# Reordering the middle of a routed mixture-of-experts kernel: group order, shared tail and first loads

## The chip, the cores and the metric

The kernel runs on one core of a Trainium2 chip. The metric is the time of one execution in microseconds (us), as the device measures it; less is better. The number of a run set is the median of its runs.

## The reference

Sixteen blocks of 128 tokens of width 128 (2,048 tokens) pass through two layers, and the input is added at the end:

```python
# layer 1, per block b (x: tokens x 128; fs: 128 x 16, the factor)
h = gelu(x @ W.T + fc_bias + cond[b] + ((x @ fs[b]) / 128 @ fs[b].T) / 16)
# layer 2: 16 experts, each takes its 256 best-scored tokens
scores = sigmoid(h @ gate_w.T)                    # tokens x 16
topk_score, topk_ids = top_k(scores.T, 256)       # per expert
xin = h[topk_ids]                                 # 16 x 256 x 128
eo = (silu(xin @ gw.T + gb) * (xin @ up_w.T + up_b)) @ down_w.T + down_b
out = zeros.at[topk_ids].add(eo * topk_score)     # scatter with addition
shared = (silu(h @ sh_gate.T) * (h @ sh_up.T)) @ sh_down.T
result = x + out + shared
```

The experts' inner width is 512, that of the shared part 256. All is float32.

## The kernel before

The program is written by hand for each engine: SP (loads and stores), PE (TensorE), ACT (ScalarE), DVE (VectorE) and POOL (GpSimd, which issues the indirect DMAs). Each engine runs its own list of instructions strictly in order and waits on semaphores; so the order of the statements in an engine's block is the schedule. No planner is involved.

**Stage 1, layer 1.** DMAs on SP's and ACT's queues bring the factor (`fs_sb`, four parts, lines 226 to 229), the mixing weights with the condition and the bias (`cf_sb[:, 0:C_FIRST]`, line 496, on ACT's queue behind two factor parts), x and the rest. PE forms the low-rank products (`low_rank`, line 291), DVE adds the weights (`weff`, line 679), PE projects (`project`, line 301), ACT applies gelu (`hT`, line 504). `logits` and the sigmoid (line 517) give `score`.

**Stage 2, threshold search.** Each expert's 256th best score is found in 15 steps. In each step DVE counts the scores over two candidates (`hits`, line 740), ACT over a third (`count_third`, line 532), PE sums the counts (`sum_counts`), DVE takes the next candidates. Other work is placed in the gaps of these steps by the lists at the head of the file: blocks of the shared part (`shared_in` and `shared_out` on PE, `shared_read` and `shared_y` on ACT, `shared_mul` on DVE) by `IN_STEPS` and `OUT_STEPS`, and copies of the transposed rows of h (`h_rows` on PE, `copy_rows` on ACT by `ROWS_STEPS`, in the order `ROWS_ORDER`; group 0 is transposed ahead of the search and copied by DVE in steps 0 and 1, line 705). Thirteen of the 16 shared blocks are started and 12 finished in the steps. When all rows are copied, SP writes rows and scores to a table in DRAM (line 256).

**Stage 3, ranks and slots.** DVE marks the chosen scores and scans them (lines 772 to 775), PE turns the counts into offsets (lines 395 and 396), DVE makes each token's slot in its expert's list (line 781), PE transposes the slots (line 402), DVE splits them into two digits (lines 786 to 788). The rest of the shared part is spread over this stage and the next by `shared_next` / `shared_slot` (tile 12's output and tile 13's input behind the offsets, line 397, the others from line 472 on).

**Stage 4, indices.** Experts are taken in the groups of `GROUPS`: expert 0, expert 1, experts 2 and 3, then three groups of four. For a group n DVE makes one-hot digits (`one_hots`, lines 800 to 804), PE multiplies them to a grid (`grid`, line 415), DVE spreads it (`spread_grid`, line 814), PE sums columns (`columns`, line 424), DVE copies the token indices (`indices`, line 823). Grids and columns of all groups use PSUM bank 0. Groups 0 to 3 are done ahead of the experts, groups 4 and 5 within experts 1 and 2. `keep_warm` (line 279) multiplies constants; its product is not used. It stands behind the slots' transposition (6 times) and ahead of expert 0 (10 times).

**Stage 5, experts.** POOL gathers an expert's rows from the table, two indirect DMAs of 128 rows each (`gather`, line 630), and later adds the weighted results to the output with two more (`scatter`, line 640). PE transposes the rows (line 434), ACT and DVE split them and the weights into high and low parts (`x_hi`, `x_lo`, `w_hi`, `w_lo`; lines 586, 839, 513, 721), PE multiplies in three products each (lines 448 to 450), ACT applies silu, DVE the product (line 832), PE the down projection (line 460), DVE the bias (line 847), ACT the mixing score (line 606). The order on POOL is fixed: gathers of experts 0 to 4, a wait until the shared part is in the output, then for each expert its scatter and one or two gathers ahead. A scatter waits until the previous expert's has landed:

```python
            def scatter(e):
                if e:
                    pool.wait_ge(scattered[(e - 1) % Y_N], landed(e - 1, Y_N, 16 * CT))
```

SP stores the shared part plus x in two halves (line 261), the second when all 16 tiles are ready, and from there on loads the weights of later experts.

## Time and profile before

| | us |
|---|---|
| median of 3 runs | 191.84 |
| lowest, highest | 189.89, 192.61 |
| the profiled execution | 190.54 |
| its span, first to last instruction | 188.7 |

| engine | busy in the span, us | share |
|---|---|---|
| PE | 146.8 | 78% |
| PE weight loads | 132.3 | 70% |
| DVE | 112.5 | 60% |
| ACT | 94.0 | 50% |
| POOL | 85.2 | 45% |

The profile is of one execution. Its times count from the span's first instruction; the execution's own time is 1.84 us longer than the span. A busy share is a mean over five stages that have different limits. The granted clock of TensorE is given as a share of full speed (1.0 is 2.4 GHz, 0.5 is 1.2 GHz); its mean here is 0.904. Lines (L640) are those of the kernel before.

### The profile page before, as it was taken

The numbers are of one execution on the slowest core, as the hardware profiler recorded it, in microseconds if no ns is written. First come the engines' busy times: TensorE is split into PE (matmuls) and PEld (weight loads), VectorE is DVE, ScalarE is ACT, GpSimd is POOL, SyncE is SP. The second block draws the span as 40 slices with busy tenths as digits, with TensorE's granted clock in tenths as the row PEclk, the third lists the DMA queues.
The fourth block names the chain that finished last, engine by engine and source line by source line (L and its number), as shares of the span: only waits on it lengthen the run. The fifth ranks groups of instructions, "written<-read, shape, count | busy, mean of one in ns | idle before, by whom it ended". The sixth has DMA issues, their size and how long they took to land.

```text
span 188.7 us, 3351 instructions
## 1 busy us (share of the span) xinstructions
PE 146.8 (78%) x1170; PEld 132.3 (70%) x1172; DVE 112.5 (60%) x329; ACT 94.0 (50%) x252; POOL 85.2 (45%) x68
## 2 busy tenths in 40 slices
PE   8598898799666948899999998877973199879500
PEld 3486787799645733899999998777963199779400
DVE  0332899899876265599977776735664046672300
ACT  3149966566300200576677786635754046754300
POOL 0000000000004475038777887567785888784660
PEclk9999999999885796999999999978999559999955
DMA  3999000008300118048668786954865643333320
GB/s 63 340 410 411 9 2 2 3 0 244 119 0 19 47 40 253 26 168 181 148 148 195 203 218 200 210 132 101 209 151 109 147 40 89 41 51 28 28 17 11
DMA packets 16176, 22.71 MB, mean 120 GB/s; under 512 B 1824, under 2 KB 10784, under 8 KB 16032
## 3 DMA queue, kind: packets, MB, share of 16 engines
q1 hardware_dynamic: 10224, 17.90, 29.3%
q0 software_dynamic: 5632, 4.46, 16.4%
q8 instruction: 9, 0.15, 0.3%
q10 hardware_dynamic: 304, 0.14, 0.3%
q14 instruction: 7, 0.06, 0.1%
HBM read 18.17 MB, written 4.33 MB: 119 GB/s over the span
## 4 chain that ended last, share of the span: by engine, by line
PE 25%; POOL 21%; DVE 19%; issue 19%; DMA 6%; ACT 4%; POOLq 1%; ACTq 1%; DVEq 0%
POOL out L640 15%; POOL rows L630 6%; PE low_banks L460 5%; DVE hits L740 4%; PE low_banks L301 4%; DVE sh_act L715 3%; PE high_banks L448 3%; PE high_banks L450 3%; PE high_banks L449 3%; DMA cf_sb<-in_cf 2%; PE high_banks L279 2%; DMA out<-y,idx 2%; DVE high_is L800 2%; DMA rows<-h_and_scores,idx 2%; DVE low_is L802 2%
## 5 line engine op out<-in xcount | busy, mean ns | idle before, releaser
L630 POOL DMA_INDIRECT rows<-h_and_scores,idx x32 | 33.8, 1057 | 69.6 <-DVE idx L823 60.8
L640 POOL DMA_INDIRECT out<-y,idx x32 | 51.2, 1600 | 28.2 <-DMA out<-y,idx 12.9
L832 DVE SCALAR_TENSOR_TENSOR act<-high_banks,wgu,silu 128x256 f32<-128x256 f32 x64 | 29.5, 482 | 16.6 <-ACT silu L593 15.6
L448 PE MATMUL high_banks<-x_hi,w_hi 128*128 128x256 f32 x128 | 38.6, 302 | 1.0 <-DVE x_lo L839 1.0
L449 PE MATMUL high_banks<-x_lo,w_hi 128*128 128x256 f32 x128 | 37.0, 289 | 0.0
L450 PE MATMUL high_banks<-x_hi,w_lo 128*128 128x256 f32 x128 | 37.0, 289 | 0.0
L593 ACT ACTIVATE silu<-high_banks,wgu 128x256 f32<-128x256 f32 x64 | 28.9, 467 | 10.2 <-PE high_banks L450 8.9
L460 PE MATMUL low_banks<-wd,act 128*128 128x128 f32 x256 | 33.6, 288 | 0.0
L460 PEld LDWEIGHTS low_banks<-wd,act 128*128 128x128 f32 x256 | 32.2, 204 | 0.0
L448 PEld LDWEIGHTS high_banks<-x_hi,w_hi 128*128 128x128 f32 x128 | 25.6, 200 | 1.3 <-DVE x_lo L839 1.2
L449 PEld LDWEIGHTS high_banks<-x_lo,w_hi 128*128 128x128 f32 x128 | 25.4, 199 | 0.0
L450 PEld LDWEIGHTS high_banks<-x_hi,w_lo 128*128 128x128 f32 x128 | 25.3, 198 | 0.0
L721 DVE TENSOR_TENSOR w_lo<-wgu,w_hi 128x512 fp32r<-128x512 f32 x32 | 21.7, 686 | 1.0
L606 ACT ACTIVATE y<-y_raw,weight 128x128 f32<-128x128 f32 x32 | 11.1, 394 | 17.8 <-DVE y_raw L847 16.2
L513 ACT ACTIVATE w_hi<-wgu 128x512 fp32r<-128x512 f32 x32 | 18.4, 623 | 0.0
L434 PE MATMUL low_banks<-cf_sb,rows 128*128 128x128 f32 x32 | 6.9, 299 | 14.4 <-DMA rows<-h_and_scores,idx 14.4
L839 DVE TENSOR_TENSOR x_lo<-low_banks,x_hi 128x256 fp32r<-128x256 f32 x16 | 6.7, 419 | 15.8 <-ACT x_hi L586 15.7
L543 ACT ACTIVATE first<-low_banks 128x128 f32<-128x128 f32 x16 | 4.4, 277 | 21.5 <-PE low_banks L355 21.5
L434 PEld LDWEIGHTS low_banks<-cf_sb,rows 128*128 128x128 f32 x32 | 3.6, 144 | 16.3 <-DMA rows<-h_and_scores,idx 16.0
L355 PE MATMUL low_banks<-sh_sb,sh_act 128*128 128x128 f32 x64 | 12.9, 313 | 0.8 <-DVE sh_act L715 0.7
L355 PEld LDWEIGHTS low_banks<-sh_sb,sh_act 128*128 128x128 f32 x64 | 9.9, 205 | 1.4 <-DVE sh_act L715 1.4
L341 PE MATMUL low_banks<-hT,sh_sb 128*128 128x128 f32 x64 | 9.9, 303 | 0.3 <-DVE sh_act L715 0.3
(114 smaller groups left out, 203.4 us busy)
## 6 DMA issues: line engine op xcount, KB each, us to landing
wgu<-in_wgu SPq DMA_DIRECT2D x16, 516.0 KB, 3.8
wd<-in_wd SPq DMA_DIRECT2D x16, 256.0 KB, 3.8
h_and_scores<-hrow SPq DMA_DIRECT2D x2, 576.0 KB, 4.3
xT_sb<-in_xT SPq DMA_DIRECT2D x4, 256.0 KB, 4.9
db_sb<-in_down_b SPq DMA_DIRECT2D x1, 1024.0 KB, 10.5
out<-first SPq DMA_DIRECT2D x2, 512.0 KB, 4.8
rows<-h_and_scores,idx POOLq DMA_INDIRECT x32, 2.9
out<-y,idx POOLq DMA_INDIRECT x32, 3.5
```

Of the source, the lines that this page charges most:

```text
L355: mm = pe.matmul(bank[2][:, 0:P], sh_act[t % 2][:, c * P:(c + 1) * P], sh_sb[:, S_D + c * P:S_D + (c + 1) * P], start=False, stop=(c == SC ...
L448: pe.matmul(to, w_hi[p][:, w], x_hi[p][:], start=True, stop=False)
L449: pe.matmul(to, w_hi[p][:, w], x_lo[p][:], start=False, stop=False)
L450: mm = pe.matmul(to, w_lo[p][:, w], x_hi[p][:], start=False, stop=True)
L460: mm = pe.matmul(down_banks[:, c, 0:P], act_sb[e % 2][:, f, c * P:(c + 1) * P], wd_sb[e % WD_N][:, f, :], start=(f == 0), stop=(f == FC - 1))
L513: act.activation(w_hi[e % 2][:, n * F:(n + 1) * F], wgu_sb[e % GU_N][:, n * F:(n + 1) * F], ACT.Copy).then_inc(w_hi_ready, 1)
L593: act.activation(silu[:, f, :], bank[4 + f][:, 0:CAP], ACT.Silu, bias=wgu_sb[e % GU_N][:, G_GB + f:G_GB + f + 1]).then_inc(silu_ready, 1)
L606: y = act.activation(y_sb[e % Y_N][:, c, :], y_raw[:, c, :], ACT.Copy, scale=weight[e % 4][:, c:c + 1])
L630: pool.indirect_dma_start(rows[e % ROWS_N][:, c, :], None, table, bass.IndirectOffsetOnAxis(ap=idx[:, e, c:c + 1], axis=0)).then_inc(gathe ...
L640: pool.indirect_dma_start(out.rearrange("b p c -> (b p) c"), bass.IndirectOffsetOnAxis(ap=idx[:, e, c:c + 1], axis=0), y_sb[e % Y_N][:, c, ...
L721: dve.tensor_tensor(w_lo[e % 2][:, n * F:(n + 1) * F], wgu_sb[e % GU_N][:, n * F:(n + 1) * F], w_hi[e % 2][:, n * F:(n + 1) * F], ALU.subt ...
L832: dve.scalar_tensor_tensor(act_sb[e % 2][:, f, :], bank[4 + f][:, CAP:2 * CAP], wgu_sb[e % GU_N][:, G_UB + f:G_UB + f + 1], silu[:, f, :], ...
```

## The change

- **First loads.** On ACT's queue the mixing weights are loaded ahead of the two factor parts.
- **Rows of h.** All four groups of rows are copied by ACT: group 0 in steps 4 and 5 of the search, no longer by DVE in steps 0 and 1. Group 2 is transposed ahead of the search, group 0 within its step 0.
- **Weights of expert 0.** DVE makes the first half of `w_lo[0]` in two pieces of 256 columns in steps 1 and 7 of the search. The second half and the first half of expert 1's follow among the indices, the second half of expert 1's within expert 0.
- **Shared tail.** Tile 13's input goes ahead of the offsets, its multiply behind the slots; tile 12's output stays behind the offsets. Inputs of tiles 14 and 15 and tile 13's output take the place of six warming products behind the slots' transposition. Outputs of tiles 14 and 15 go between the index steps of groups 0 and 1.
- **Index order.** Group 1's one-hots come behind group 0's indices. Group 1 uses PSUM bank 5. Group 3 moves from ahead of the experts into expert 0 (`e < 3` for `e in (1, 2)`), its one-hots stand ahead of expert 0's gated steps. Eight warming products stand ahead of grid 2, six ahead of expert 0.

SP's block changes only in its wait for the rows, POOL's not at all. The diff without its context, with the functions it removes left out:

```diff
-ROWS_STEPS = [1, 1, 2, 3, 10, 11]
-ROWS_ORDER = [2, 1, 3]
-UPPER_STEP = 6
-SLOTS = B - len(OUT_STEPS)
+ROWS_STEPS = [1, 1, 2, 3, 4, 5, 10, 11]
+ROWS_ORDER = [2, 1, 0, 3]
+UPPER_STEP, LOWER_STEPS = 6, [1, 7]
...
+        def index_bank(n):
+
+            return bank[5] if n == 1 else bank[0]
...
-            sp.wait_ge(hrow_first, 1)
-            sp.wait_ge(hrow_ready, 3)
+            sp.wait_ge(hrow_ready, 4)
...
-            h_rows(0)
+            h_rows(ROWS_ORDER[0])
...
-            h_rows(ROWS_ORDER[0])
+            h_rows(ROWS_ORDER[1])
 
             for n in range(STEPS):
                 sum_counts(n)
                 if n < 2:
-                    h_rows(ROWS_ORDER[n + 1])
+                    h_rows(ROWS_ORDER[n + 2])
 
                 if n - 1 in OUT_STEPS:
                     shared_out(OUT_STEPS.index(n - 1), [SC - 1])
                 shared_behind(n, lambda t: shared_out(t, range(SC - 1)), shared_in)
             shared_out(len(OUT_STEPS) - 1, [SC - 1])
+            shared_in(13)
 
             pe.wait_ge(rank_counted, 1)
             pe.matmul(bank[0][:, 8:10], lower, rank_cnt[:, 1:3], start=True, stop=False)
             pe.matmul(bank[0][:, 8:10], ones, rank_cnt[:, 0:2], start=False, stop=True).then_inc(offs_ready, 1)
-            shared_next()
-
-            pe.wait_ge(hrow_ready, 3)
+            shared_out(12)
+
+            pe.wait_ge(hrow_ready, 4)
             pe.wait_ge(slot_ready, 1)
             for h in range(HB):
                 mm = pe.matmul(bank[3][:, h * P:(h + 1) * P], slot[:, h * P:(h + 1) * P], ident16[:],
                                start=True, stop=True)
             mm.then_inc(slotT, 1)
-            keep_warm(6, bank[6])
+            shared_in(14)
+            shared_out(13)
+            shared_in(15)
 
...
-                if n:
-                    pe.wait_ge(idx_ready, n)
+                if n > 1:
+                    pe.wait_ge(idx_ready, n if n > 2 else 1)
...
-                    mm = pe.matmul(bank[0][0:V * size, 0:V * size], high_is[n % 2][:, at], numbered[n % 2][:, at],
...
             pe.wait_ge(tables_ready, 1)
             grid(0)
             columns(0)
+            shared_out(14)
             grid(1)
+            shared_out(15)
             columns(1)
-            shared_next()
+            keep_warm(8)
             grid(2)
-            shared_next()
             columns(2)
-            grid(3)
-            shared_next()
-            columns(3)
             pe.wait_ge(first_ready, B)
-            keep_warm(10, bank[7])
+            keep_warm(6)
             transpose_rows(0)
             for e in range(E):
                 gate_up(e)
-                if e in (1, 2):
+                if e < 3:
                     grid(e + 3)
                 if e + 1 < E:
                     transpose_rows(e + 1)
                 down(e)
-                if e in (1, 2):
+                if e < 3:
                     columns(e + 3)
 
         @block.scalar
         def _(act):
+            act.dma_start(cf_sb[:, 0:C_FIRST], cf[:, 0:C_FIRST]).then_inc(ld_wt, 16)
             for n in range(2, 4):
                 load_fs(act, n)
-            act.dma_start(cf_sb[:, 0:C_FIRST], cf[:, 0:C_FIRST]).then_inc(ld_wt, 16)
...
             shared_behind(STEPS - 1, shared_y, shared_read)
             for n in range(2):
                 upper_weights(1, n)
-            for n in range(SLOTS):
-                shared_slot(n, shared_y, shared_read)
+            shared_read(13)
+            shared_y(12)
+            shared_read(14)
+            shared_y(13)
+            shared_read(15)
+            shared_y(14)
+            shared_y(15)
...
-                if n < 2:
-                    copy_rows(n)
+                if n in LOWER_STEPS:
+
+                    m = LOWER_STEPS.index(n)
+                    dve.wait_ge(w_hi_ready, 1)
+                    part = dve.tensor_tensor(w_lo[0][:, m * CAP:(m + 1) * CAP], wgu_sb[0][:, m * CAP:(m + 1) * CAP],
+                                             w_hi[0][:, m * CAP:(m + 1) * CAP], ALU.subtract)
+                    if m:
+                        part.then_inc(w_lo_ready, 1)
                 if n - 2 in IN_STEPS:
                     shared_mul(IN_STEPS.index(n - 2))
...
             dve.tensor_tensor(slot[:], above[:], equal[:], ALU.add).then_inc(slot_ready, 1)
+            shared_mul(13)
...
             one_hots(0)
-            one_hots(1)
+            shared_mul(14)
             spread_grid(0)
             indices(0)
+            one_hots(1)
+            shared_mul(15)
             spread_grid(1)
             indices(1)
-            shared_mul(B - 3)
             one_hots(2)
+            lower_weights(0, 1)
             spread_grid(2)
-            shared_mul(B - 2)
             indices(2)
-            one_hots(3)
-            spread_grid(3)
-            shared_mul(B - 1)
-            indices(3)
-            for e in range(2):
-                for n in range(2):
-                    lower_weights(e, n)
+            lower_weights(1, 0)
             dve.wait_ge(ld_db, 16)
             lower_rows(0)
+            one_hots(3)
             for e in range(E):
                 gated(e)
-                if e in (1, 2):
+                if e < 3:
                     spread_grid(e + 3)
                 if e + 1 < E:
                     lower_rows(e + 1)
+                if e == 0:
+                    lower_weights(1, 1)
                 if e + 2 < E:
                     lower_weights(e + 2, 0)
                 biased(e)
-                if e in (1, 2):
+                if e < 3:
                     indices(e + 3)
                 if e + 2 < E:
                     lower_weights(e + 2, 1)
```

## Rows read from the trace of the kernel before

**Rows 1.** Page, part 4: the chain that ended last, by line.

```profile
POOL out L640 15%; POOL rows L630 6%; PE low_banks L460 5%; DVE hits L740 4%; PE low_banks L301 4%; DVE sh_act L715 3%; PE high_banks L448 3%; PE high_banks L450 3%; PE high_banks L449 3%; DMA cf_sb<-in_cf 2%; PE high_banks L279 2%; DMA out<-y,idx 2%; DVE high_is L800 2%; DMA rows<-h_and_scores,idx 2%; DVE low_is L802 2%
```

**Rows 2.** Windows: us, each engine's busy us and count, PEclk, DMA share, GB/s.

```profile
47.40:76.00 28.60, 19.50 (x147) 14.38 (x149) 17.16 (x41) 4.32 (x13) 10.73 (x10) 0.76 0.27 80
...
83.20:183.20 100.00, 79.23 (x651) 76.71 (x649) 59.71 (x125) 55.89 (x142) 74.26 (x54) 0.92 0.57 127
```

**Rows 3.** Timeline of POOL: start, duration, what [idle before, releaser].

```profile
58.78 1.14 POOL L630 DMA_INDIRECT rows<-h_and_scores,idx  x1 [58.33 <-DVE idx L823]
...
71.49 1.34 POOL L630 DMA_INDIRECT rows<-h_and_scores,idx  x1 [0.30 <-issue]
...
73.14 0.94 POOL L630 DMA_INDIRECT rows<-h_and_scores,idx  x1 [0.30 <-issue]
...
83.20 1.67 POOL L640 DMA_INDIRECT out<-y,idx  x1 [9.12 <-ACT y L606]
```

**Rows 4.** Page, part 5: count, busy us, mean ns, idle before and releaser.

```profile
L630 POOL DMA_INDIRECT rows<-h_and_scores,idx x32 | 33.8, 1057 | 69.6 <-DVE idx L823 60.8
L640 POOL DMA_INDIRECT out<-y,idx x32 | 51.2, 1600 | 28.2 <-DMA out<-y,idx 12.9
```

**Rows 5.** Waits of POOL, 83 to 189 us: total us, times, longest.

```profile
POOL out L640 <- DMA out<-y,idx: 12.9, 11, 3.0
```

**Rows 6.** Timeline, first products of experts 0 and 1.

```profile
75.98 0.39 PE L448 MATMUL high_banks<-x_hi,w_hi 128*128 128x256 f32 x1 [1.00 <-DVE x_lo L839]
...
80.88 0.36 PE L448 MATMUL high_banks<-x_hi,w_hi 128*128 128x256 f32 x1
```

**Rows 7.** Timeline of the start.

```profile
2.34 0.60 ACTq L496 DMA_DIRECT2D cf_sb<-in_cf  x1
...
6.79 0.23 DVE L674 TENSOR_SCALAR biasT<-cf_sb 128x16 f32<-128x16 f32 x1 [5.56 <-DMA cf_sb<-in_cf]
...
7.67 2.07 PE L301 MATMUL low_banks<-xT_sb,weff 128*128 128x128 f32 x8 [2.15 <-DVE weff L679]
```

**Rows 8.** DMA issues from 2 to 2.2 us: KB each, us to landing.

```profile
xT_sb<-in_xT SPq DMA_DIRECT2D x1, 256.0 KB, 4.4
...
fs_sb<-in_fsT ACTq DMA_DIRECT2D x1, 32.0 KB, 2.4
```

**Rows 9.** Windows, three steps of the threshold search.

```profile
26.00:32.00 6.00, 5.51 (x48) 4.97 (x47) 5.65 (x31) 3.61 (x14) 0.00 (x0) 1.00 0.01 3
```

**Rows 10.** Timeline between ranks and slots.

```profile
50.97 1.92 PE L341 MATMUL high_banks<-hT,sh_sb 128*128 128x128 f32 x8
...
53.13 0.42 DVE L786 TENSOR_SCALAR place_of<-low_banks 128x256 int16<-128x256 f32 x1 [1.79 <-PE low_banks L402]
```

**Rows 11.** Windows of 1 us, behind the ranks.

```profile
49.00:50.00 1.00, 0.25 (x3) 0.25 (x4) 0.97 (x4) 1.00 (x3) 0.00 (x0) 1.00 0.08 23
...
51.00:52.00 1.00, 1.00 (x6) 1.00 (x6) 0.34 (x1) 0.28 (x1) 0.00 (x0) 0.50 0.03 8
```

**Rows 12.** Timeline of the indices and the warming products.

```profile
55.63 0.62 DVE L800 TENSOR_TENSOR high_is<-high,digit 128x256 f16<-128x256 int16 x1
...
57.15 0.27 DVE L814 TENSOR_TENSOR spread<-low_banks,spread_at 16x128 f16<-16x128 f32 x1
...
57.70 0.16 DVE L823 CAST idx<-low_banks 128x2 int32<-128x2 f32 x1 [0.28 <-PE low_banks L424]
...
58.01 0.55 PE L415 MATMUL low_banks<-numbered,high_is 128*16 128x16 f16 x16 [0.34 <-DVE idx L823]
...
71.20 3.56 PE L279 MATMUL high_banks<-const-bfloat16-1.0 128*128 128x512 bf16 x9 [0.59 <-ACT first L543]
```

**Rows 13.** Page, part 5: the subtraction of the weights' high part.

```profile
L721 DVE TENSOR_TENSOR w_lo<-wgu,w_hi 128x512 fp32r<-128x512 f32 x32 | 21.7, 686 | 1.0
```

**Rows 14.** Tile rows, 40 to 90 us, all twelve gathers: issue to landing.

```profile
DMA to landing us min/median/max: 2.5/3.3/4.6
```

**Rows 15.** Timeline of DVE: the index copy within expert 1.

```profile
87.47 0.15 DVE L823 CAST idx<-low_banks 128x8 int32<-128x8 f32 x1
```

More of the change, by code:

```diff
@@ L171, in moe_program @@
         y_ready, h_ready, hrow_T = sem("y_ready"), sem("h_ready"), sem("hrow_T")
-        hrow_ready, hrow_first = sem("hrow_ready"), sem("hrow_first")
+        hrow_ready = sem("hrow_ready")
         logits_ready, score_ready, scoreT, hscore_ready = (
@@ L217, in shared_behind @@
                 finish(OUT_STEPS.index(n))
-        def shared_slot(n, finish, start):
-            if len(OUT_STEPS) + n < B:
-                finish(len(OUT_STEPS) + n)
-            if len(IN_STEPS) + n < B:
-                start(len(IN_STEPS) + n)
         def load_fs(queue, n):
@@ L387, in _ @@
             shared_out(len(OUT_STEPS) - 1, [SC - 1])
-            slot_n = iter(range(SLOTS))
-            def shared_next():
-                shared_slot(next(slot_n), shared_out, shared_in)
+            shared_in(13)
             pe.wait_ge(rank_counted, 1)
@@ L414, in grid @@
                     at = slice(b * V * size, (b + 1) * V * size)
[L415 removed]
+                    mm = pe.matmul(index_bank(n)[0:V * size, 0:V * size], high_is[n % 2][:, at], numbered[n % 2][:, at],
                                    start=(b == 0), stop=(b == B - 1))
@@ L423, in columns @@
                 for e in range(size):
-                    mm = pe.matmul(bank[0][:, 256 + CT * e:256 + CT * (e + 1)],
+                    mm = pe.matmul(index_bank(n)[:, 256 + CT * e:256 + CT * (e + 1)],
                                    spread[0:V * size, e].rearrange("k h v -> k (h v)"), tile_at[size][:],
@@ L545, in copy_rows @@
             def copy_rows(g, blocks):
-                act.wait_ge(hrow_T, 2 + ROWS_ORDER.index(g))
+                act.wait_ge(hrow_T, 1 + ROWS_ORDER.index(g))
                 return act.activation(hrow[:, 4 * g + blocks.start:4 * g + blocks.stop, 0:P],
@@ L700, in _ @@
             dve.tensor_copy(ident16[:], ident)
-            def copy_rows(n):
-                dve.wait_ge(hrow_T, 1)
-                part = dve.tensor_copy(hrow[:, 2 * n:2 * n + 2, 0:P],
-                                       rows_bank[0][:, 2 * n * P:2 * (n + 1) * P].rearrange("p (b o) -> p b o", o=P))
-                if n:
-                    part.then_inc(hrow_first, 1)
             def shared_mul(t):
@@ L814, in spread_grid @@
                 dve.tensor_tensor(spread[0:V * size, 0:size],
-                                  bank[0][0:V * size, 0:V * size].rearrange("k (v e) -> k e v", e=size)[
+                                  index_bank(n)[0:V * size, 0:V * size].rearrange("k (v e) -> k e v", e=size)[
                                       :, :, None, :].broadcast_to(shape),
@@ L822, in indices @@
                 dve.wait_ge(idx_summed, n + 1)
-                dve.tensor_copy(idx[:, at:at + size, :], bank[0][:, 256:256 + CT * size].rearrange(
+                dve.tensor_copy(idx[:, at:at + size, :], index_bank(n)[:, 256:256 + CT * size].rearrange(
                     "p (e c) -> p e c", c=CT)).then_inc(idx_ready, 1)
```

## The prediction

> **What bounds the kernel now.** I read the chain of waits by line first [rows 1]: no engine owns it, but its largest line is POOL's scatters (15%), with POOL's gathers next (6%). So the question is from when on POOL holds it. The busy time by stretch [rows 2] answers that: between 83.2 and 183.2 us POOL is busy 74.3 of 100 us. POOL's timeline [rows 3] has the first gather at 58.78, the tenth at 73.14, then nothing until the first scatter at 83.20, and a 0.30 us issue gap before each indirect DMA. From 83.20 on 32 scatters and 22 gathers are left; with the means of the page [rows 4] they cost 32 x (1.60 + 0.30) + 22 x (1.06 + 0.30) = 91 of those 100 us. Most of the rest is waiting for the previous expert's scatter to land, 12.9 us in 11 waits [rows 5]. That is over 6 us per expert, while expert 0 on TensorE took 4.9 (75.98 to 80.88 [rows 6]). So **the end is the time of the first scatter plus a POOL sequence of 105.5 us** (188.7 - 83.2), and POOL's program is not edited. The change is worth the microseconds by which it moves the scatter at 83.20. What to see in the stretch before it: TensorE is busy 19.5 of 28.6 us at a mean clock of 0.76 [rows 2], and expert 0, whose rows were requested early, starts only at 75.98.
>
> **The start: weights ahead of the factor.** The mixing weights' DMA is issued at 2.34, behind two factor DMAs, and releases VectorE at 6.79; the first projection runs at 7.67 [rows 7]. Issued at 0.74 it lands up to 1.6 us earlier. Late next: the factor, whose last part then starts near 2.0 and at 2.4 us to landing [rows 8] arrives near 4.5, so that with 0.8 us of low-rank products and 0.7 of mixing the weights are ready near 6.1; and the first quarter of x, 4.4 us from its issue at 2.08 [rows 8], at 6.5. The projection moves to about 6.6: **-1.0 us**, between -0.4 (the factor slower by the 0.6 us of an issue) and -1.2 (x's landing is the floor). All up to the end of the threshold search is a chain behind it and shifts with it.
>
> **The threshold search.** VectorE loses two row copies (steps 0 and 1) and gains two subtractions of the same 256 columns (steps 1 and 7, where it has no shared multiply). ScalarE's two copies of 0.38 us more fall in steps 4 and 5; from 26 to 32 us, with such a copy in one step, ScalarE was busy 3.61 of 6 us and VectorE 5.65 [rows 9]: VectorE is the bound and covers them. Net 0, between -0.1 and +0.8 (both copies uncovered).
>
> **From the slots to expert 0's indices.** VectorE has sat idle 1.79 us at 53.13, since 51.34, for the slots' transposition, which stands behind tile 13's shared products, 1.92 us [rows 10]. The change puts these ahead of the rank offsets, where TensorE was busy 0.25 of 1 us [rows 11]. The transposition then follows the slots at once and place_of starts near 51.9: -1.2 us (tile 13's multiply, 0.42, ends by then, beside it). Group 0's one-hots take from 53.13 to 55.63 [rows 10, 12], 2.5 us, so to 54.4. Group 1's (55.63 to 57.15 [rows 12]) no longer stand ahead of spread_grid(0); one multiply of 0.42 does, beside the grid's 0.55. With 0.7 us from the spread to the end of the index copy (57.15 to 57.86), index 0 is ready at 55.7: -2.1. This needs TensorE to be through tile 14's and 15's first products and tile 13's output by 54.5: 2 x 1.0 (half of 1.92) + 0.7 us from 51.8, if at full clock.
>
> **From there to expert 0**, still on the old time axis. Group 1's one-hots and a multiply to 57.6; grid, output 15 and columns: index 1 at 59.0. Group 2's one-hots (1.6, a little over group 1's) and half a set of lower weights (0.69 [rows 13]) to 61.3. TensorE meanwhile runs 8 warming products; nine took 3.56 us at half clock [rows 12], so they end at 60.7 (full) or 62.4 (half). Grid 2, spread and columns: index 2 at 62.0 or 63.5. Group 3 has left this path. Six more warming products (1.3 to 2.6), then 1.2 us from their end to the first expert product, as from 74.76 to 75.98 today. Expert 0 starts at 64.5 to 67.2; I take 65.6, nearest to full clock in the second batch. With the front: **64.6** for 75.98. Its rows don't hold it: its second gather starts near 57. SP's second store of the shared part, and two weight loads behind it on its queue, do move with the last shared tile from 70.8 to about 58, beside the first gathers; but the slowest landing of the first twelve gathers, among them two beside that store today, was 4.6 us [rows 14], so the rows are there by 62.
>
> **What comes back.** Group 3's grid, spread and indices now sit inside expert 0, as group 4's do inside expert 1 today, and the gather of expert 4 stands ahead of the first scatter. Today that gather filled POOL's idle time, and the scatter began 7.22 us after expert 0. In expert 1 today the index copy ends at 87.62 [rows 15], 6.7 us after its start; expert 0 will look like that, since its gated steps then wait for one_hots(3). Then POOL has a pickup of 0.3 and two gathers with their gaps, 2.6: the scatter stands at +9.65; y is ready before. That is +2.4 us. First scatter: 64.6 + 9.65 = 74.25 for 83.20, **-8.95 us**. Expert 0 grows to about 6.4 us, but the second expert's scatter comes up on POOL 2 x 1.90 + 2 x 1.36 = 6.5 us after the first, so y stays ahead by the two gathers.
> What the two gathers cost depends on VectorE beside them: the one at 71.49 took 1.34 us next to subtractions of two SBUF operands, the one at 73.14, with most of it alone, 0.94 [rows 3]. The sum takes the page's mean; the bounds are -0.2 and +0.6 for the pair. The Trainium skill ("SBUF — State Buffer", section Who interferes with whom) says that a VectorE instruction with two SBUF inputs contends with a GpSimd instruction that reads SBUF; by it both, beside one-hots and subtractions, would run at the long value, and the sum would be 182.2 instead of 181.6.
>
> **Sum.** 190.54 (the profiled execution; its span is 188.7) - 8.95 = 181.6 us. That execution lies 0.7% under the median of 191.84; from the median it would be 182.9. I take **182.3**.
>
> **Rivals.**
> 1. *The clock stays low from the slots to expert 0.* For: it stood at 0.50 by 51 after a microsecond with little work [rows 11], and grids and columns leave TensorE holes here too. Then the shared products last until 56.5, index 0 comes as today, expert 0 starts near 66.5 with the front: 1.9 us more, 184.2. Against: the moved products lie in just those holes. 0.2.
> 2. *VectorE's queue makes expert 4's index late*: one subtraction more than in today's expert 1 (0.7), the gathers long (0.6), and the front at its smaller end (0.6): 184.2. 0.12.
> 3. *POOL's sequence shrinks too*, since results lie ready earlier than POOL asks and some of the 12.9 us goes: 3 us of it would give 179.3. Against: these waits are for scatters, not for results. 0.08.
> 4. *The other side: scatters land later.* Each expert's first scatter waits for the previous expert's. If prefetches and gathers fall differently beside them, 15 waits pay: 8.95 / 15 = 0.6 us each eats the gain, from 0.85 us on it is 2% slower, 195.7. For: landings are uneven, 2.5 to 4.6 us among the first gathers alone [rows 14]. Against: the same loads run beside the same scatters as today, and the waits are 1.2 us on average now. 0.04, half of that slower.
> 5. *It doesn't do what it says*: expert 0 gains its 10 us, but grid 3 is held up in TensorE's queue and expert 4's index, with the scatter behind it, comes after expert 1 only, near 80: 188. Against: grid 3 directly follows expert 0's products, and its one-hots end 2 us into them. 0.05.
>
> **How the numbers follow.** The forecast (181 to 184) has 0.51. The range 179.0 to 187.0 takes in rivals 1 to 3 and the spread of the runs shown (189.89 to 192.61); it leaves out 4, 5 and tails of 1 and 2, nearly 0.2. Two per cent, about what can be told from no change, is 188.0 and 195.7: faster 0.89, same 0.09, slower 0.02.
>
> **What would show it.** Right: projection before 7; place_of near 51, the first gather near 56; expert 0's first product at 64 to 66; expert 4's two gathers directly ahead of the first scatter at 74 to 75; some 105 us from there to the end, still in POOL's hands. Wrong: half clock from 50 to 56; expert 4's index later than 7.5 us after expert 0's start; waits for landing scatters well above 12.9 us.

## The result, and the profile after

The changed kernel takes 184.42 us (median of 10 runs, 180.07 to 187.23) for 191.91 (10 runs, 189.19 to 192.61), 7.5 us less. The ratio is 0.953, with a 95% interval of 0.9447 to 0.9614; of 191.91 that is 9.0 us. Executions of one kernel come in a faster and a slower kind; every ratio here compares the faster ones alone, so it can differ from that of the medians, and the profiled execution of the changed kernel is one of the slower. It took 185.56 us, with a span of 183.8. The forecast was 182.3, with a range of 179 to 187.

The start, from the timeline of the changed kernel (start us, duration, engine and line, what, count [idle before, releaser]):

```profile
0.74 0.39 ACTq L485 DMA_DIRECT2D cf_sb<-in_cf  x1
...
2.67 0.23 DVE L670 TENSOR_SCALAR biasT<-cf_sb 128x16 f32<-128x16 f32 x1 [1.44 <-DMA cf_sb<-in_cf]
...
6.67 2.04 PE L296 MATMUL low_banks<-xT_sb,weff 128*128 128x128 f32 x8 [1.08 <-DMA xT_sb<-in_xT]
...
16.78 0.38 ACT L508 ACTIVATE score<-high_banks 128x256 f32<-128x256 f32 x1
```

The weights release VectorE at 2.67 for 6.79, and the first projection runs at 6.67 for 7.67 [rows 7]. What ends TensorE's wait there is now x in this execution, as the forecast's floor said.

From the slots to expert 0, in the same timeline:

```profile
50.02 1.11 PE L336 MATMUL low_banks<-hT,sh_sb 128*128 128x128 f32 x8
50.21 0.42 DVE L781 TENSOR_SCALAR place_of<-low_banks 128x256 int16<-128x256 f32 x1
...
53.97 0.16 DVE L818 CAST idx<-low_banks 128x2 int32<-128x2 f32 x1 [0.27 <-PE low_banks L417]
...
57.38 1.69 PE L274 MATMUL high_banks<-const-bfloat16-1.0 128*128 128x512 bf16 x7 [0.16 <-issue]
...
60.31 0.16 DVE L818 CAST idx<-low_banks 128x4 int32<-128x4 f32 x1 [0.29 <-PE low_banks L417]
...
62.91 0.39 PE L441 MATMUL high_banks<-x_hi,w_hi 128*128 128x256 f32 x1 [1.00 <-DVE x_lo L834]
```

Eight shared products take 1.11 us for 1.92 [rows 10], seven warming products 1.69 where nine took 3.56 [rows 12]. Windows of the two stretches (us; each engine's busy us and count; granted clock; DMA share; GB/s) confirm it:

```profile
47.40:62.91 15.51, 11.56 (x118) 8.56 (x117) 11.86 (x31) 3.81 (x12) 6.27 (x6) 1.00 0.33 93
73.78:178.20 104.42, 79.69 (x622) 77.61 (x620) 57.10 (x119) 54.12 (x138) 75.03 (x54) 0.88 0.55 120
```

Between ranks and expert 0 the granted clock is 1.00, the 2.4 GHz level, for a mean of 0.76 before [rows 2]. From the first scatter on, POOL is busy about as long as before (75.03 for 74.26 us), but in 104.4 us instead of 100. POOL's timeline:

```profile
55.04 1.16 POOL L626 DMA_INDIRECT rows<-h_and_scores,idx  x1 [54.60 <-DVE idx L818]
...
69.87 2.35 POOL L626 DMA_INDIRECT rows<-h_and_scores,idx  x1 [3.75 <-DVE idx L818]
72.53 0.95 POOL L626 DMA_INDIRECT rows<-h_and_scores,idx  x1 [0.30 <-issue]
73.78 1.60 POOL L636 DMA_INDIRECT out<-y,idx  x1 [0.30 <-issue]
...
95.78 1.87 POOL L636 DMA_INDIRECT out<-y,idx  x1 [3.36 <-DMA out<-y,idx]
...
132.33 1.02 POOL L626 DMA_INDIRECT rows<-h_and_scores,idx  x1 [0.31 <-issue]
136.92 1.57 POOL L636 DMA_INDIRECT out<-y,idx  x1 [3.57 <-DMA out<-y,idx]
...
169.50 1.55 POOL L636 DMA_INDIRECT out<-y,idx  x1 [3.81 <-ACT y L602]
```

The first scatter stands at 73.78 for 83.20 [rows 3]. From it to the end of the last scatter, called **the sequence** below, it is 104.4 us for 100.0. The scatters and gathers themselves, from part 5 of the page (count, busy us, mean ns, idle before and releaser), cost 2.3 us more in all than in [rows 4], 1.1 of it in the scatters:

```profile
L626 POOL DMA_INDIRECT rows<-h_and_scores,idx x32 | 35.0, 1093 | 67.6 <-DVE idx L818 58.7
L636 POOL DMA_INDIRECT out<-y,idx x32 | 52.3, 1633 | 23.0 <-DMA out<-y,idx 11.9
```

POOL's waits (total us, times, longest) look harmless against [rows 5]; they are fewer and longer, and one of another kind has come:

```profile
POOL out L636 <- DMA out<-y,idx: 11.9, 7, 3.6
...
POOL out L636 <- ACT y L602: 3.8, 1, 3.8
```

The sums of the profiled executions, forecast beside measured (us, difference to before):

| step | forecast | measured |
|---|---|---|
| start to the scores | -1.0 | -1.58 |
| scores to place_of | -1.2 | -1.34 |
| place_of to expert 0's index | -0.9 | -0.81 |
| index to expert 0's first product | -8.28 | -9.34 |
| first product to first scatter | +2.43 | +3.65 |
| **first scatter** | **-8.95** | **-9.42** |
| the sequence | 0 | +4.43 |
| **execution** | **-8.95** | **-4.98** |

The first scatter moved as forecast, and in this pair of profiles half of the gain came back behind it. The medians differ by 7.5 us and not by 5.0, so one pair does not say how much comes back as a rule. The experiments ask what gives it back, and how much of that is the change's.

### The profile page after: what moved, and what is told of

Read it like the earlier page. It is cut to its first block, busy times and chain, and to the rows that moved or that the text cites. A ratio compares the mean times of both kernels' runs of the same rounds, so it can differ in the third digit from the quotient of the medians.

```text
span 183.8 us, 3348 instructions
## 1 busy us (share of the span) xinstructions
PE 143.6 (78%) x1169; PEld 131.1 (71%) x1170; DVE 111.7 (61%) x328; ACT 94.1 (51%) x254; POOL 87.4 (48%) x68
## 4 chain that ended last, share of the span: by engine, by line
POOL 28%; issue 27%; DVE 18%; PE 14%; DMA 5%; ACT 4%; POOLq 1%; SPq 1%; ACTq 0%; DVEq 0%
POOL out L636 19%; POOL rows L626 9%; DVE hits L728 4%; PE low_banks L453 4%; PE low_banks L296 3%; DVE sh_act L703 3%; DMA rows<-h_and_scores,idx 3%; DMA xT_sb<-in_xT 2%; PE high_banks L274 2%; DVE cand L751 2%; DVE passed L745 1%; POOLq L71 1%; ACT hT L495 1%; PE high_banks L286 1%; PE low_banks L427 1%
## 5 line engine op out<-in xcount | busy, mean ns | idle before, releaser
L626 POOL DMA_INDIRECT rows<-h_and_scores,idx x32 | 35.0, 1093 | 67.6 <-DVE idx L818 58.7
L636 POOL DMA_INDIRECT out<-y,idx x32 | 52.3, 1633 | 23.0 <-DMA out<-y,idx 11.9
L453 PE MATMUL low_banks<-wd,act 128*128 128x128 f32 x256 | 37.0, 307 | 0.0
L453 PEld LDWEIGHTS low_banks<-wd,act 128*128 128x128 f32 x256 | 35.7, 223 | 0.0
L427 PE MATMUL low_banks<-cf_sb,rows 128*128 128x128 f32 x32 | 7.2, 310 | 18.6 <-DMA rows<-h_and_scores,idx 18.6
L709 DVE TENSOR_TENSOR w_lo<-wgu,w_hi 128x512 fp32r<-128x512 f32 x31 | 21.2, 685 | 0.9
L578 ACT ACTIVATE weight<-rows 128x2 f32<-128x2 f32 x16 | 3.2, 200 | 16.6 <-DMA rows<-h_and_scores,idx 16.6
L350 PE MATMUL low_banks<-sh_sb,sh_act 128*128 128x128 f32 x64 | 11.7, 290 | 0.0
L842 DVE TENSOR_TENSOR y_raw<-low_banks,db_sb 128x256 f32<-128x256 f32 x15 | 6.3, 422 | 8.1 <-PE low_banks L453 8.1
```

The source lines that it names most:

```text
L350: mm = pe.matmul(bank[2][:, 0:P], sh_act[t % 2][:, c * P:(c + 1) * P], sh_sb[:, S_D + c * P:S_D + (c + 1) * P], start=False, stop=(c == SC ...
L427: tr = pe.transpose(bank[3][:, c * P:(c + 1) * P], rows[e % ROWS_N][:, c, 0:P], ident)
L453: mm = pe.matmul(down_banks[:, c, 0:P], act_sb[e % 2][:, f, c * P:(c + 1) * P], wd_sb[e % WD_N][:, f, :], start=(f == 0), stop=(f == FC - 1))
L626: pool.indirect_dma_start(rows[e % ROWS_N][:, c, :], None, table, bass.IndirectOffsetOnAxis(ap=idx[:, e, c:c + 1], axis=0)).then_inc(gathe ...
L636: pool.indirect_dma_start(out.rearrange("b p c -> (b p) c"), bass.IndirectOffsetOnAxis(ap=idx[:, e, c:c + 1], axis=0), y_sb[e % Y_N][:, c, ...
L709: dve.tensor_tensor(w_lo[e % 2][:, n * F:(n + 1) * F], wgu_sb[e % GU_N][:, n * F:(n + 1) * F], w_hi[e % 2][:, n * F:(n + 1) * F], ALU.subt ...
```

## The experiments

Times below are medians; "place n" is the wait of expert n's first scatter for expert n-1's second to land, beyond the issue gap of 0.30 to 0.31 us. In the kernel before, and in most kernels here, POOL issues one gather ahead of the scatters at places 3, 6, 9 and 12, two ahead of the others, and none from place 14 on.

### The parts of the change

**Only the start** (the kernel before, with the mixing weights' DMA moved):

```diff
+            act.dma_start(cf_sb[:, 0:C_FIRST], cf[:, 0:C_FIRST]).then_inc(ld_wt, 16)
...
-            act.dma_start(cf_sb[:, 0:C_FIRST], cf[:, 0:C_FIRST]).then_inc(ld_wt, 16)
```

> The kernel before with one edit: on ScalarE's queue the mixing weights are loaded ahead of the two factor parts. Theory P: the first projection goes from 7.67 to 6.67 us as in the changed kernel, the score from 18.36 to 16.8 (1.0 us from the loads, 0.6 us more because TensorE's clock is up for more of the last projections), the first scatter from 83.2 to 81.6: 1.6 us less, about 190.3 where the kernel before has 191.9. Rival: only the 1.0 us of the load counts, or it is swallowed by POOL's waits: 191 to 192.

It took 189.74 us for 191.67 by the medians, and the ratio is 0.9796 (0.9668 to 0.9924): it is faster, but a gain of 2% is neither shown nor excluded. Its profile, POOL's timeline, shows more moved than either alternative said:

```profile
54.23 1.14 POOL L630 DMA_INDIRECT rows<-h_and_scores,idx  x1 [53.78 <-DVE idx L823]
...
78.40 1.67 POOL L640 DMA_INDIRECT out<-y,idx  x1 [8.96 <-ACT y L606]
...
173.19 1.55 POOL L640 DMA_INDIRECT out<-y,idx  x1 [3.75 <-ACT y L606]
```

The first gather came 4.6 us and the first scatter 4.8 us earlier than before. 3.2 us of it lay ahead of the scores (15.14 us, where 16.8 was expected); 0.9 us more came because the eight shared products in front of the slots' transposition took 1.06 us there, not 1.92. The sequence was 103.6, so most of the 4.8 us did not reach the end. Places 3, 6 and 9 wait 0.33, 2.21 and 3.27, and scatter 14 waits for a late y, which it does not in the profile of before.

**Group 3 ahead of the experts again**, the rest as changed:

```diff
+            grid(3)
+            columns(3)
...
-                if e < 3:
+                if e in (1, 2):
...
+            one_hots(3)
+            spread_grid(3)
+            indices(3)
```

> The changed kernel with group 3 (experts 4 to 7) back ahead of expert 0: its one-hots, grid, spread and indices run before the first product, as in the kernel before; all else as changed. Theory P: expert 0 starts 4 us later, at about 67, but the gathers of expert 4 fill POOL's idle time again and the first scatter stands 7.2 us behind the start, at 74.2 to 74.6: 0.5 to 1 us slower than the changed kernel, about 185.5, so the deferral of group 3 was worth little. Rival (the early start of expert 0 is what pays): 4 us slower, 188 to 189.

187.06 us, a ratio of 0.9798 (0.9597 to 0.9999), between the two expectations; the first scatter at 77.35, the sequence 102.0. From the scores to the first scatter it is 60.9 us, for 57.0 and 58.4 in two executions of the changed kernel, 64.8 in two of before and 63.3 with only the start moved: by these profiles, moving group 3 out of the way is worth 2.5 to 3.9 us of the 4.9 to 7.8 between them. Part of that may be the clock's: over the 24 us ahead of the first scatter the granted clock was 0.79 here, 1.00 and 0.93 in the two of the changed kernel.

**The changed kernel once more**, unchanged:

> The changed kernel again, unchanged, for a second profile. Theory P (the end is the first scatter plus a POOL sequence that does not depend on the change): the first scatter at 73.8 us within 0.3, and the sequence from it to the span's end back near the 105.5 us of the kernel before, so 181 to 183 us. Theory L (the scatters land later in the new order, so part of the gain is given back for good): the first scatter at 73.8 too, but again 109 to 110 us behind it, 184 to 186 us, with single waits of over 3 us for a landing scatter at the places with only one gather between two scatters.

186.17 us (183.8 to 189.19, 4 runs); first scatter 74.61, sequence 103.8, place 3 3.17, place 9 2.75. That is as theory L said, with the first scatter 0.8 us later than either theory had it. **The kernel before once more**:

> The kernel before, unchanged, for a second profile. The question is whether 100.0 us from the first scatter to the end of the last one is typical of it. If the changed kernel's 104.4 and 103.8 us come from its new order (theory L), this stays at 99.5 to 101; if such differences are only from execution to execution, it may come out at 103 or more.

191.89 us (one run); first scatter 82.27, sequence 102.3, between the two expectations. So the sequence of before itself lies between 100.0 and 102.3, mostly by place 9 (1.65 and 3.58). Against that, what the change gives back is 1.5 to 4.4 us; against the kernel with only the start moved, whose middle is that of before and whose sequence is 103.6, it is 0.1 to 0.8. Place by place the profiles say more. Place 3 waits 0.29 to 0.91 in the four profiles above in which group 3 is ahead of the experts, and 3.05 and 3.17 in the two of the changed kernel: that wait is the change's. Place 6 goes the other way (1.54 to 2.71, then 0.70 and 0.60). Place 9 does not tell the two apart (1.65 to 3.58, then 3.26 and 2.75).

**Other group sizes**, as a second way to bring expert 0 forward:

```diff
-GROUPS = [(0, 1), (1, 1), (2, 2), (4, 4), (8, 4), (12, 4)]
+GROUPS = [(0, 1), (1, 2), (3, 2), (5, 4), (9, 4), (13, 3)]
```

> The changed kernel with expert 4 in an early group: groups of 1, 2, 2, 4, 4, 3 experts in place of 1, 1, 2, 4, 4, 4, so the first three groups carry five experts and expert 4's gathers no longer wait for group 3 within expert 0. Theory P: ten gathers run without a break until about 68.5 us, expert 0 starts at 62.9 as in the changed kernel, and the first scatter begins when its y is ready, 70.3 plus 0.3 to 0.9, instead of 73.8: about 3 us less, 181 us. Theory L: the first scatter is as early, but the time comes back in waits for landing scatters: 183 to 185 us. Rival C (POOL is held by VectorE at these gathers): the gather that took 2.35 us beside one-hots takes about 1 us here and the first scatter 1.6.

182.14 us, a ratio of 0.955 (0.9395 to 0.9705): 2.3 us less than the changed kernel by the medians, no less by the ratios. First scatter 71.98, sequence 104.1. Expert 4's gathers no longer hold up the first scatter, and take 0.95 and 0.94 us as rival C said, but the first scatter took 2.24, not 1.6. The sequence stays long.

### What gives the gain back

Theory L: the expert weights that SP loads beside the scatters delay their landing. **No loads** (this kernel leaves out the weights of experts 4 to 15 and computes them with those of 0 to 3):

```diff
             for e in range(2, E):
                 if e >= GU_N:
-                    sp.wait_ge(act_ready, (e - GU_N + 1) * FC)
-                    sp.dma_start(wgu_sb[e % GU_N][:], wgu[e]).then_inc(ld_wgu[e % GU_N], 16)
+                    break
```

> The changed kernel without the weight loads of experts 4 to 15: these experts compute with the weights of experts 0 to 3 that are already there; everything else runs. So 9.3 MB of loads no longer run beside the scatters. Theory L (a scatter lands late when weight loads stand ahead of it on the DMA engines): the two waits of about 3 us for a landing scatter, at the places with one gather between two scatters, fall to 1 us or less, the sequence from the first scatter to the end of the last one goes from 104 to 98 to 100 us, 179 to 181 us. Rival R (a landing takes its time whatever else runs, and one gather is too little cover): the waits stay near 3 us and the time at 184 to 186.

178.96 us, a ratio of 0.9398 (0.931 to 0.9486); the sequence 96.8 (the profiled execution, at 176.42 us, is the shortest of four). Of POOL's waits for scatters this is left:

```profile
POOL out L633 <- DMA out<-y,idx: 7.7, 6, 2.1
```

Place 3 fell from 3.05 to 1.49, which is more than the 1 us that theory L allowed, place 9 from 3.26 to 0.35, and the late y of expert 14 was gone. **Two gathers behind every expert**, as cover for the landing:

```diff
-                ahead = 1 if e % 3 == 2 else 2
+                ahead = 2
```

> The changed kernel with one edit on POOL: always two gathers behind a scatter as long as there are any (before: one behind every third), so each of the first 11 scatters is covered by two gathers and the last five by none. Theory L: the three waits at one-gather places go; five scatters without a gather cost about 5.4 us each, eleven 6.6 to 6.9: 99 to 102 instead of 104 us from the first scatter to the end of the last one, 180 to 183 us, and TensorE waits less than 18 us for gathered rows. Rival: the landing waits move to the end, where nothing covers them, 2 to 3 us each on five scatters: 185 to 187.

183.99 us, a ratio of 0.9581 (0.9477 to 0.9686); the sequence 101.9. The waits at places 3 to 11 fell from 7.7 to 4.4 us together (place 3 still waits 2.03 behind its two gathers), but the gathers ran out early, and the scatters at the last four places wait 1.6 to 1.8 each. The sequence is what theory L said, the time is not: nothing that the median shows. **Finishing late experts ahead of the next transposition** (`LATE = 13`, the bias and the scale likewise):

```diff
+                if e >= LATE:
+                    down(e)
...
-                down(e)
+                if e < LATE:
+                    down(e)
```

> The changed kernel with expert 13's, 14's and 15's down product, bias and scaling put ahead of the next expert's row transposition on TensorE, VectorE and ScalarE (before, the down product of expert e stands in order behind the transposition that waits for expert e+1's gather). Theory T (scatter 14 waits 3.2 to 3.5 us for a y that stands behind expert 15's gather, at half clock): scatter 14's wait turns into one for scatter 13's landing of about 2 us, scatter 14 starts 1.3 to 1.9 us earlier and the end with it: 183 to 184 where the changed kernel has 185. Rival: scatter 15's own y, behind the same gather, sets the end: no change, 185.

184.2 us, a ratio of 0.9548 (0.9449 to 0.9646). POOL's timeline shows why nothing came:

```profile
170.45 1.55 POOL L643 DMA_INDIRECT out<-y,idx  x1 [2.07 <-DMA out<-y,idx]
...
176.51 1.54 POOL L643 DMA_INDIRECT out<-y,idx  x1 [2.66 <-ACT y L606]
```

Scatter 14 no longer waits for its y, but scatter 15 does, as the rival said. The wait was only passed on.

**Eight weight buffers for four**, so that the loads of experts 0 to 7 lie at the start, with nothing left out:

```diff
-ROWS_N, Y_N, GU_N, WD_N = 8, 4, 4, 4
+ROWS_N, Y_N, GU_N, WD_N = 8, 4, 8, 8
```

> The changed kernel with eight instead of four weight buffers of each kind, so that the weights of experts 0 to 7 are loaded at the start and only eight experts' weights (for twelve) are loaded beside the scatters. Theory L (weight loads beside the scatters delay their landing; without any of them the sequence from the first scatter was 96.8 for 104.4 us, the waits for landing 7.7 for 11.9 us): a third of the loads goes, and it is the third that lies beside experts 0 to 7, so 2 to 3 us of sequence go: 101 to 102.5 us, a time of 181 to 182.5 us. Rival S (the sequence is longer since gathers and scatters stand beside other work of VectorE and TensorE at half clock; loads matter only at the very end): the sequence stays at 103.5 to 104.5 and the time at 184 to 185. Second rival: the additional loads at the start delay rows or tables, and the first scatter comes later than 74.6 us by a microsecond or more.

181.85 us, a ratio of 0.9504 (0.9415 to 0.9593; the changed kernel has 0.953), inside what L expected; but the sequence of the profiled execution, at 188.28 us, was 104.7, a miss. Its first scatter stands at 76.26, late as the second rival had it, but the scores came at 17.82 there, and from them to the first scatter it is 58.4 us, as in the changed kernel once more. The sequence says where my expectation was wrong: the remaining eight loads still begin behind expert 0, so it is the later places that became free, not those of experts 0 to 7. POOL's timeline:

```profile
99.28 1.85 POOL L640 DMA_INDIRECT out<-y,idx  x1 [4.39 <-DMA out<-y,idx]
...
121.44 1.57 POOL L640 DMA_INDIRECT out<-y,idx  x1 [3.25 <-DMA out<-y,idx]
139.74 1.57 POOL L640 DMA_INDIRECT out<-y,idx  x1 [0.70 <-DMA out<-y,idx]
```

Places 3 and 6, beside loads, wait 4.08 and 2.94; place 9, behind the last load, 0.39, all in one execution. That made a sharper test. **Twelve buffers**:

```diff
-ROWS_N, Y_N, GU_N, WD_N = 8, 4, 4, 4
+ROWS_N, Y_N, GU_N, WD_N = 8, 4, 12, 12
```

> The changed kernel with twelve weight buffers of each kind: the weights of experts 0 to 11 are loaded at the start, and only four experts' weights beside the scatters, from expert 0's end to expert 3's (some 67 to 87 us). With eight buffers the loads lay at 69.6 to 116.1 us, the scatters 3 and 6 (behind one gather) waited 4.09 and 2.94 us, and scatter 9, free of loads, 0.39. Theory L (a scatter behind one gather waits long only when weight loads run beside it): now scatters 3, 6 and 9 wait at most 1 us each, the sequence from the first scatter to the end of the last falls from 103.8 to 104.4 us to 97.5 to 100, and the time from 184.4 to 179 to 181. Rival S (the waits come from the later experts' own work, clock and VectorE, and the load beside scatter 9 was chance): one or two waits of 2.5 us or more stay among these three, sequence 102 or more, time above 182. Scatter 14's wait for its scaled result (3.3 us) is not touched by either.

179.74 us (176.15 to 181.63, 6 runs) for 192.32 of before (11 runs). SP's timeline has its last two loads at 84 us:

```profile
83.64 0.33 SPq L265 DMA_DIRECT2D wgu<-in_wgu  x1
84.61 0.33 SPq L268 DMA_DIRECT2D wd<-in_wd  x1
```

SP's timeline in the changed kernel, just ahead of its two long waits for landing, has these:

```profile
90.25 0.33 SPq L261 DMA_DIRECT2D wgu<-in_wgu  x1
...
131.20 0.33 SPq L261 DMA_DIRECT2D wgu<-in_wgu  x1
```

And POOL's timeline with twelve buffers, places 3, 6, 9 and then 14:

```profile
92.43 1.57 POOL L640 DMA_INDIRECT out<-y,idx  x1 [1.75 <-DMA out<-y,idx]
110.97 1.57 POOL L640 DMA_INDIRECT out<-y,idx  x1 [0.66 <-DMA out<-y,idx]
129.69 1.57 POOL L640 DMA_INDIRECT out<-y,idx  x1 [0.67 <-DMA out<-y,idx]
...
160.17 1.55 POOL L640 DMA_INDIRECT out<-y,idx  x1 [2.18 <-DMA out<-y,idx]
```

The three places wait 1.44, 0.35 and 0.36 (theory L allowed 1), the sequence is 96.9 us, less than either theory gave and as short as without any loads. The profiled execution took 176.27 us, less than the median: by the medians the loads' move is worth 4.7 us, not the 7.6 by which the two sequences differ.

The late y of expert 14 went too, which neither theory expected. It goes with the clock. TensorE idles there for expert 15's rows, here in the changed kernel:

```profile
163.56 0.50 PE L427 MATMUL low_banks<-cf_sb,rows 128*128 128x128 f32 x2 [2.08 <-DMA rows<-h_and_scores,idx]
```

Behind that the granted clock is 0.50, the 1.2 GHz level, from 164.5 to 166.5 us. All six profiles with a late y at scatter 14 have such a stretch there, behind 2.0 to 2.2 us of idling, and two of them are of kernels with group 3 ahead of the experts; five profiles without the late y have 1.00 throughout. So it is not the new order's. Why the clock stayed up with twelve buffers was not tested. TensorE's waits for gathered rows fell with POOL's (15.6 us for 18.6).

**Both ideas together**, the new groups and eight buffers; and with two gathers everywhere on top:

> Both: groups of sizes 1, 2, 2, 4, 4, 3 (first scatter at 71.98 for 73.78 when alone, 182.1 us) and eight weight buffers. If the two act at different places (start of the sequence, and inside it) they add: first scatter near 72, sequence 101 to 102.5, a time of 178.5 to 180.5 us. If the earlier scatters are only given back (rival: the sequence ends when TensorE's last experts end, not by POOL), the time stays at 181 to 182.5.

> The same with two gathers behind each expert's first pair everywhere (in place of one behind every third). With the changed kernel alone this took the sequence from 104.4 to 101.9 us but left the time at 184.0. If the long waits at the places with one gather are due to weight loads alone, they are gone already and nothing comes: within 1 us of the kernel without it, and more uncovered scatters at the end (five at 1.7 us of waiting each for three) may cost 1 to 2 us. If they are due to the lack of cover, another 1 to 2 us go: 177 to 179 us.

178.99 us (176.02 to 181.61, 5 runs), the sequence 99.8; and 178.77, a ratio of 0.9299 (0.9185 to 0.9413), the sequence 99.3. By the medians the two ideas about add up (2.3 and 2.6 us alone, 5.4 together). Two gathers take place 6 from 2.74 to nothing and lose it again at the end, as the first alternative had it. The last one's interval lies wholly below that of the changed kernel; the first one and the twelve buffers lie below it by their medians.

### Where a load has to fall

Put side by side, the issue of the nearest `wgu` load against that of the second scatter of the expert before (us; minus is earlier; within 2.5 us), and the wait that follows:

| kernel | place 3 | place 6 | place 9 |
|---|---|---|---|
| before | -2.1: 0.3 | -0.7: 2.7 | -1.0: 1.7 |
| before, again | -2.0: 0.9 | -1.3: 1.5 | +0.9: 3.6 |
| changed | +0.7: 3.1 | +1.6: 0.7 | +0.8: 3.3 |
| changed, again | +0.7: 3.2 | +1.6: 0.6 | +0.8: 2.7 |
| only the start | -2.0: 0.3 | -1.1: 2.2 | +0.8: 3.3 |
| group 3 ahead | -1.8: 0.4 | -1.4: 1.7 | -0.5: 2.0 |
| late experts first | +0.7: 3.4 | +1.4: 2.0 | -1.2: 1.5 |
| new groups | -2.1: 0.7 | -0.3: 2.6 | +1.2: 3.5 |
| new groups, eight buffers | -2.1: 0.6 | -0.6: 2.7 | none: 0.4 |
| eight buffers | +0.7: 4.1 | -0.2: 2.9 | none: 0.4 |
| twelve buffers | none: 1.4 | none: 0.4 | none: 0.4 |
| no loads | none: 1.5 | none: 0.4 | none: 0.4 |

In these rows a load issued from 0.7 us before the scatter to 1.2 after it goes with 2.0 to 4.1 us of waiting, one that is 1.0 to 1.4 earlier with 1.5 to 2.2, one that is 1.8 or more earlier with 0.3 to 0.9, one 1.4 to 1.6 behind it with 0.6 to 2.0, none with 0.4 (1.4 and 1.5 at place 3). It is a pattern, no sharp rule. Place 12 is a check on it: it has one gather too but no load within 4 us in any of these kernels, and waits 0.4 at most in all of them. The clock does not explain the long waits: it was 1.00 through those of places 3 and 9 in the changed kernel (89.5 to 96 and 130 to 137 us), of place 6 in the kernel before (118 to 124) and of place 6 with new groups and eight buffers (107 to 114).

What is left at place 3 without loads has another candidate. Between that scatter's issue and its landing the profile has a transfer of 0.02 MB on the queue that it calls instruction (q8), in the kernel without loads and in that with twelve buffers, and the scatter lands 4.4 us behind its issue; at places 6 and 9, where that transfer began 0.9 us behind the issue or earlier, it is 3.3 to 3.5. (A smaller one on queue q14, 1.8 and 2.0 us behind the issue at place 6, came without such a delay.) In the kernel before the larger one came 4.9 us behind the scatter of place 3, in the changed one 2.6. No run moved it.

The change shifts the loads at place 3: loads follow TensorE, scatters follow POOL, and the first scatter now stands 10.87 us behind expert 0's first product for 7.22. The load that came 2.8 us behind that scatter now comes 0.7 behind it. With the new groups the distance is 8.30 us, and place 3 is as in the kernel before. That the two follow each other so was only read from the traces; no run moved the loads alone by a microsecond or two.

The Trainium skill ("DMA: Bandwidth & Descriptors", section Issuing engines are not separate DMA queues) says that DMAs started by different engines run on the same 16 DMA engines and interleave there. The runs agree: SP's loads and POOL's scatters stand on separate queues (q1 and q0 in the profile's list of queues), and at places 6 and 9 the scatters land sooner where the loads are gone.

## Why the prediction was right in its sign and mechanism, and where it was off

**The end is the first scatter plus POOL's sequence.** Right: the first scatter moved by 9.4 us, and the span ends 5.5 to 5.6 us behind POOL's last scatter in all 14 profiles. That the sequence is fixed at 105.5 us from there to the end of the span was the term that failed: it became 110.0 here, and it is not fixed in the kernel before either (107.8 in its second profile). "Against: the same loads run beside the same scatters as today" was the sentence that failed: the same loads ran, but at other scatters. Rival 4 came in part, 4.4 us over 15 waits in this pair of profiles, or 0.3 us each for the 0.6 at which it would have eaten the gain; and it comes in a few long waits, not evenly. Place 3 alone gave 2.8 us, place 9 1.6, expert 14's y 1.6 and the scatters themselves 1.1, while place 6 gained 2.0. Of these, places 3 and 6 are the change's. Place 9 and the late y differ as much between profiles with the middle of before; and of place 3's 2.8 us, 1.2 stay when the loads are gone. So how much of the 4.4 us is the change's is known only in bounds, as little as 0.1 us against the kernel with only the start moved. The sign that the prediction named, waits well above 12.9 us, did not show it: their sum fell to 11.9.

Rival 3, a sequence that shrinks, had the wrong sign in both profiles of the changed kernel, and rival 5 did not come: expert 4's gathers stand directly ahead of the first scatter.

**The start.** Right at the projection (-1.0). The 0.6 us more at the scores lies in the last 16 products (2.84 us for 3.45), and it is not the change's alone: the scores come between 13.70 and 18.36 us in the profiled executions of this study.

**The search.** Right: from the scores to the slots 32.55 us for 32.56. The two copies that moved to ScalarE cost nothing.

**Slots to expert 0's index, and to expert 0.** Right within 0.1 and 0.1 us up to the index. Rival 1, a clock that stays low, did not come in this execution: the clock was full throughout. Expert 0 came 1.7 us earlier than 64.6; 1.1 us of that lies behind the index, where I took a mixed clock, and 0.6 ahead of the scores. It is no rule of the new order: of the seven profiles with it up to expert 0, five have a stretch at a granted clock of 0.50 somewhere from 53 to 61 us, and there the first product stands 47.5 to 47.7 us behind the scores, for 46.1 and 46.2 in the two at full clock. So rival 1 did come in those, at about 1.5 us.

**Expert 0 to the first scatter.** The index copy ended 6.70 us behind the first product (6.7 forecast), so the late index of rival 2 did not come. Its long gathers did: the two cost 3.91 us with their gaps for the 2.6 in the sum, beyond the bound of +0.6. VectorE's timeline beside them:

```profile
69.53 0.67 DVE L709 TENSOR_TENSOR w_lo<-wgu,w_hi 128x512 fp32r<-128x512 f32 x1
70.13 0.67 DVE L795 TENSOR_TENSOR high_is<-high,digit 128x1024 f16<-128x1024 int16 x1
70.73 0.68 DVE L797 TENSOR_TENSOR low_is<-low,digit 128x1024 f16<-128x1024 int16 x1
71.44 0.69 DVE L799 TENSOR_TENSOR numbered<-low_is,number 128x1024 f16<-128x1024 f16 x1
72.05 1.65 DVE L827 SCALAR_TENSOR_TENSOR act<-high_banks,wgu,silu 128x256 f32<-128x256 f32 x4
```

The gather of 2.35 us runs from 69.87 to 72.22, beside the four of them with two SBUF operands; the next, 0.95 us, beside products with one operand in PSUM. The weight loads do not make it: without those of experts 4 to 15 the same gather took 2.36. Where group 3's index work is placed otherwise (group 3 ahead, new groups), expert 4's gathers took 0.94 to 0.95. The error of 1.2 us here and the 1.7 us ahead of it nearly cancelled, so it is luck that the first scatter came out nearer than its terms.

The Trainium skill ("SBUF — State Buffer", section Who interferes with whom) says that a VectorE instruction with two SBUF inputs contends with a GpSimd instruction that reads SBUF. The trace fits this, and shows a size that I had not taken: I priced it by the one row of 1.34 us, where VectorE had only a part of the time such work.

## What to carry to other kernels

Before calling a tail fixed because its program is not edited, ask what paces each of its parts: here the loads follow one engine and the scatters another, and a change ahead of them moved one against the other by 2 us, so that a load came to stand beside a wait with little cover. Take a second profile of the unchanged kernel before explaining a few microseconds of a tail: here its own tail differed by 2.3 us. Where memory allows it, try taking prefetches that can run in an idle stretch out of one that is paced by small indirect transfers; here that was worth more (184.4 to 179.7 us by the medians) than the new groups (to 182.1). And a price taken from one row needs a look at what stood beside that row.

## What was not expected of the hardware

- An indirect gather's issue took 2.35 us (2.35 or 2.36 in six more profiles) beside four VectorE instructions with two SBUF operands, for 0.94 to 0.95 beside others; a first scatter beside one-hots took 2.23 to 2.25 us for 1.60.
- The same eight projection products took 2.04 us in the changed kernel and 1.13 in the profiled execution without loads, and the scores came at 16.78 and 13.70. In the first of these traces the granted clock is recorded only from 13.6 us on, so the 1.00 that its windows give for those products is no reading. The second profile of the changed kernel has readings: eight products took 1.13 us at a granted clock of 1.00 (6.28 to 7.41 us) and 2.08 at 0.50 (7.98 to 10.06). So the clock ahead of the scores is a part of the spread between executions of one kernel; how large a part was not worked out.
